# One load and one split for a batch's transposed context, in place of two halves each

## The chip, the cores and the metric

The kernel runs on 1 core of one Trainium2 chip. The time is the device time of the core in microseconds. Before the change it is 464.73 us, the median of 3 runs (464.24 to 465.14).

## What is computed

A cross-attention block with a residual, for 16 batches of 100 text rows and 361 context rows, width 512, 16 heads of 32. The mask is all true.

```
a = layernorm(ctx) * gamma + beta
Q = x @ Wq.T;  K = a @ Wk.T;  V = a @ Wv.T         (16 heads of 32)
attn = softmax(Q @ K.T * 32**-0.5, masked)
out = x + tanh(gate) * ((attn @ V) @ Wo.T)
```

## The kernel before, in words

Each engine has its own hand-written program; semaphores join them. TensorE's products with weights are split products: each operand is kept as a high part rounded to the fast float format (fp32r) and a low part, its rest, and three matmuls (high by high, high by low, low by high; lines 374 to 376) make one product. Layer normalization is folded in: the K and V projections run on the raw transposed context, and the row factors are applied afterwards.

The transposed context of one batch is `cT`, 128 partitions by 4 chunks of 361 columns (1444 columns, 722 KB). There is a single buffer. SyncE's queue loads it (`load_cT`, line 238), ScalarE casts it to the high part (`keep_nT_hi`, line 741), VectorE subtracts the high part from it for the low part (`keep_nT_lo`, line 1135). High and low parts have two buffers each, for even batches nTh and nTl, for odd ones wqh and wql. So a batch's load has to wait for the subtract of the batch before it (`nT_lo`), the cast for the load (`cT_in`) and, for the buffer, for the V projection two batches before (`v_in_psum`). All three work in halves of two chunks (722 columns, 361 KB); batch 0 is split in quarters by `keep_first_nT_hi` and `keep_first_nT_lo`.

The main loop's step b does the scores of batch b, its softmax and value products, the K and V projections of batch b+1, the split of batch b+2 and the load of batch b+3. TensorE's order in a step (line 637) is: scores(b,0), v_projection(b+1,0), probability_sums(b-1), scores(b,1), k_projection(b+1,0) and (b+1,1), scores(b,2), v_projection(b+1,1), scores(b,3), k_projection(b+1,2) and (b+1,3), v_projection(b+1,2), from step 4 on out_projection(b-4), and values(b,0..3). scores(b,g) waits until ScalarE has copied the group before out of PSUM (`s_kept`, keep_scores, line 759); v_projection(n,1) waits for keep_v(n,0) (`v_kept`, lines 500 and 752), which scales V out of the same PSUM bank; values(b,g) waits for the exponentials of its group (line 525).

ScalarE (line 866): in steps 0 to 3 the first half's cast is the first thing of the step, and the second half's stands between keep_scores(b,1) and keep_v(b+1,0). From step 4 on the first half's stands after exponentials(b,0), before keep_scores(b,2), and the second half's between exponentials(b,2) and (b,3). In steps 5 and 7 a batch's statistics (key_means, key_variances) are taken early in the step besides those of another at its end.

VectorE (line 1267): column maxima of the scores (column_maximum), the shift by the row maximum that GpSimd reduces, keep_k (K out of PSUM), add_chunks (sums of probabilities), scale_attn. The first half's subtract stands after keep_k(b+1,0), the second half's after shift(b,3) or keep_k(b+1,3), before add_chunks.

SyncE (line 337) issues, in step b: the reciprocals of batch b-1 out to memory and back as a broadcast (write_recips, spread_recips: one DMA and four), load_cT(b+3,0), load_x, write_std, spread_std(b+2), load_ctx (the context rows for the statistics, waiting for `aggregated`), load_cT(b+3,1), store. The queue issues in order, so what stands behind a wait waits too.

## Time and profile before

| | before |
|---|---|
| runs (3) | median 464.73 us, 464.24 to 465.14 |
| profiled execution | 464.59 us |
| its span | 462.8 us |
| TensorE busy | 457.2 us (99%) |
| VectorE busy | 375.0 us (81%) |
| ScalarE busy | 333.3 us (72%) |
| GpSimd busy | 116.8 us (25%) |
| DMA | 45.12 MB, mean 97 GB/s |

PE is TensorE (PEld its weight loads, which overlap), ACT ScalarE, DVE VectorE, POOL GpSimd, SPq the queue of SyncE that issues the DMAs. The span is that of the recorded instructions; the execution's own time is 1.8 us longer. An idle time in brackets is the engine's gap before the instruction, with what ended it; "issue" is a gap for which the records show no wait. L519 is line 519 of the kernel.

### The profile page before, as it was taken

The page shows a single profiled execution, that of the slowest core. Times are in us where ns is not written, and L with a number is a line of the kernel's source. Part 1 is how long each engine was busy: PE and PEld are TensorE (multiplying, and loading weights), DVE is VectorE, ACT ScalarE, POOL GpSimd, SP SyncE. Part 2 cuts the span into 40 slices and gives each one's busy share as a digit, 9 for nine tenths or more (in the row PEclk, how much of TensorE's full clock was granted, in tenths as well). Part 3 has the DMA queues.
Part 4 walks back from the last instruction along what each step waited for, and adds up shares of the span by engine and source line. Part 5 has one row for each costly group of instructions (what it writes and reads, how often), then busy time and mean ns, then how long its engine had stood idle before and what let it go on. Part 6 is the DMA issues. An engine that isn't in the chain of part 4 may idle for free.

```text
span 462.8 us, 13013 instructions
## 1 busy us (share of the span) xinstructions
PE 457.2 (99%) x5487; PEld 395.3 (85%) x5487; DVE 375.0 (81%) x646; ACT 333.3 (72%) x573; POOL 116.8 (25%) x71
## 2 busy tenths in 40 slices
PE   9999999999999999999999999999999999999997
PEld 8889888888888887888988888888888888889886
DVE  6387979896989799788969787897878597889882
ACT  4563757978797988997979979747576586759650
POOL 0000014151515140232323141313223231425600
PEclk9999999999999999999999999999999999999999
DMA  8987441323232321425043121212122123101101
GB/s 243 322 250 252 129 129 49 102 68 103 67 103 85 103 85 39 151 81 183 22 139 130 58 83 52 89 52 77 62 56 69 44 67 127 53 21 42 38 3 71
DMA packets 31906, 45.12 MB, mean 97 GB/s; under 512 B 5768, under 2 KB 24024, under 8 KB 31848
## 3 DMA queue, kind: packets, MB, share of 16 engines
q1 hardware_dynamic: 31848, 44.29, 30.3%
q8 instruction: 43, 0.70, 0.6%
q14 instruction: 15, 0.12, 0.1%
HBM read 40.24 MB, written 4.02 MB: 96 GB/s over the span
## 4 chain that ended last, share of the span: by engine, by line
PE 86%; DVE 8%; ACT 2%; DMA 1%; SPq 1%; issue 1%; POOL 1%; DVEq 0%; POOLq 0%; ACTq 0%
PE ps_w L374 22%; PE ps_w L375 20%; PE ps_w L376 20%; PE ps_s L519 10%; PE ps_av L539 6%; PE ps_av L552 2%; DMA v_all<-in_xT 1%; DVE maxima L1151 1%; DVE probs L1160 1%; PE ps_s L374 1%; PE ps_s L375 1%; PE ps_s L376 1%; DVE maxima L1155 1%; DVE q_sb L1160 1%; DVE recip_bc L1224 1%
## 5 line engine op out<-in xcount | busy, mean ns | idle before, releaser
L973 POOL PARTITION_ALL_REDUCE maxima<-maxima x64 | 115.7, 1808 | 302.0 <-DVE maxima L1155 302.0
L765 ACT ACTIVATE probs<-ps_s,key_all 128x400 f32<-128x400 f32 x180 | 110.2, 682 | 37.8 <-PE ps_s L519 37.6
L1160 DVE TENSOR_TENSOR probs<-probs,maxima 128x1200 f32<-128x1200 f32 x60 | 83.6, 1394 | 3.4 <-POOL maxima L973 3.4
L772 ACT ACTIVATE probs<-probs 128x1200 f32<-128x1200 f32 x60 | 72.2, 1204 | 19.2 <-DVE probs L1160 19.0
L519 PEld LDWEIGHTS ps_s<-q_sb,kT 32*128 32x128 f32 (+1 forms) x1536 | 46.2, 179 | 15.0 <-issue 14.3
L519 PE MATMUL ps_s<-q_sb,kT 32*128 32x100 f32 (+1 forms) x1536 | 56.9, 277 | 0.0
L1151 DVE TENSOR_TENSOR maxima<-probs 128x400 f32<-128x400 f32 x60 | 36.6, 610 | 19.9 <-ACT probs L765 19.4
L756 ACT ACTIVATE v_all<-ps_w,key_all 128x512 f32<-128x512 f32 (+1 forms) x47 | 32.0, 680 | 23.5 <-PE ps_w L376 23.5
L374 PE MATMUL ps_w<-wqh,wkh 128*128 128x362 f32 x128 | 43.6, 341 | 0.0
L376 PE MATMUL ps_w<-wqh,wkl 128*128 128x362 f32 x128 | 42.3, 331 | 0.0
L375 PE MATMUL ps_w<-wql,wkh 128*128 128x362 f32 x128 | 41.7, 325 | 0.0
L1155 DVE TENSOR_TENSOR maxima<-maxima,probs 128x400 f32<-128x400 f32 x60 | 34.5, 576 | 6.2
L374 PE MATMUL ps_w<-wvh,nTh 128*128 128x512 f32 (+1 forms) x96 | 39.1, 408 | 0.0
L374 PE MATMUL ps_w<-nTh,wkh 128*128 128x362 f32 x112 | 38.2, 342 | 0.0
L375 PE MATMUL ps_w<-wvl,nTh 128*128 128x512 f32 (+1 forms) x96 | 38.0, 396 | 0.0
L376 PE MATMUL ps_w<-wvh,nTl 128*128 128x512 f32 (+1 forms) x96 | 37.8, 394 | 0.0
L374 PE MATMUL ps_w<-wvh,wqh 128*128 128x512 f32 (+1 forms) x92 | 37.6, 409 | 0.1
L375 PE MATMUL ps_w<-nTl,wkh 128*128 128x362 f32 x112 | 36.8, 329 | 0.0
L376 PE MATMUL ps_w<-nTh,wkl 128*128 128x362 f32 x112 | 36.5, 326 | 0.0
L375 PE MATMUL ps_w<-wvl,wqh 128*128 128x512 f32 (+1 forms) x92 | 36.2, 393 | 0.0
L376 PE MATMUL ps_w<-wvh,wql 128*128 128x512 f32 (+1 forms) x92 | 36.1, 392 | 0.0
L1171 DVE TENSOR_TENSOR prob_sums<-prob_sums,probs 128x400 f32<-128x400 f32 x56 | 32.7, 584 | 1.9
(176 smaller groups left out, 945.5 us busy)
## 6 DMA issues: line engine op xcount, KB each, us to landing
cT<-in_ctxT SPq DMA_DIRECT2D x32, 361.0 KB, 3.1
ctx_sb<-in_ctx SPq DMA_DIRECT2D x16, 512.0 KB, 3.9
ctx_sb<-in_ctx SPq DMA_DIRECT2D x16, 210.0 KB, 4.4
std_bc<-std_scratch SPq DMA_DIRECT2D x16, 180.5 KB, 3.2
recip_bc<-recip_scratch SPq DMA_DIRECT2D x56, 50.0 KB, 1.9
v_all<-in_xT SPq DMA_DIRECT2D x3, 800.0 KB, 7.6
x_all<-in_xT SPq DMA_DIRECT2D x12, 200.0 KB, 3.1
out_columns_dram<-x_all SPq DMA_DIRECT2D x12, 200.0 KB, 2.3
```

The lines of the kernel that those rows point to most:

```text
L374: nc.tensor.matmul(dst, wh, mh, start=start, stop=False)
L375: nc.tensor.matmul(dst, wh, ml, start=False, stop=False)
L376: return nc.tensor.matmul(dst, wl, mh, start=False, stop=stop)
L519: last = nc.tensor.matmul(ps_s[0:rows[c], j, c * T:(c + 1) * T], kT[at, b % 2, g, c * P:c * P + rows[c]], q_sb[at, g, b * T:(b + 1) * T], ...
L756: nc.scalar.activation(v_sb[0:rows[c], b % 2, c], v_bank(b, c)[0:rows[c]], ACT.Identity, scale=key_all[0:rows[c], b, 1, c:c + 1]).then_inc ...
L765: nc.scalar.activation(probs_of(b)[:, g, c].rearrange("p (j t) -> p j t", j=HG), ps_s[:, :, c * T:(c + 1) * T], ACT.Identity, bias=key_all ...
L772: nc.scalar.activation(probs_of(b)[:, g], probs_of(b)[:, g], ACT.Exp, scale=scale).then_inc(probs_ready, 1)
L973: nc.gpsimd.partition_all_reduce(rowmax[:, g % 2], colmax[:, g % 2], P, bass.bass_isa.ReduceOp.max).then_inc(rowmax_ready, 1)
L1151: nc.vector.tensor_tensor(colmax[:, g % 2], probs_of(b)[:, g, 0], probs_of(b)[:, g, 1], ALU.max).then_inc(max_partial, 1)
L1155: nc.vector.tensor_tensor(colmax[:, g % 2], colmax[:, g % 2], probs_of(b)[:, g, 2], ALU.max).then_inc(colmax_ready, 1)
L1160: nc.vector.tensor_tensor(probs_of(b)[:, g], probs_of(b)[:, g], rowmax[:, g % 2:g % 2 + 1].to_broadcast([P, SC, GT]), ALU.subtract).then_i ...
L1171: nc.vector.tensor_tensor(prob_sums[:, g], prob_sums[:, g], probs[:, g, 2], ALU.add).then_inc(added, 1)
```

## The change

A batch's transposed context comes in one DMA of 722 KB instead of two of 361 KB, on one semaphore, and each of its two splits is one operation of 1444 columns instead of two of 722. The load stands where the second half's load stood, and waits for the whole subtract of the batch before. The cast stands at the second half's place in steps 0 to 3 and at the first half's place from step 4 on. The subtract stands at the second half's place throughout. Batch 0's quarters stay, and their first waits for the whole load. The semaphores count as before (4 for a batch).

```diff
@@ -180,7 +180,7 @@
         wk_in, wv_in, wo_in = sem("wk_in"), sem("wv_in"), sem("wo_in")
         xT_first = [sem(f"xT_first{k}") for k in range(DC)]
         xT_in = [sem("xT_in0"), sem("xT_in1")]
-        ctx_in, cT_in = [sem("ctx_in0"), sem("ctx_in1")], [sem("cT_in0"), sem("cT_in1")]
+        ctx_in, cT_in = [sem("ctx_in0"), sem("ctx_in1")], sem("cT_in")
         x_in, x_last_in = [sem("x_in0"), sem("x_in1")], sem("x_last_in")
         ones_ready, setup, bg_ready, picks_ready = sem("ones_ready"), sem("setup"), sem("bg_ready"), sem("picks_ready")
         maskT_kept, count_in_psum = sem("maskT_kept"), sem("count_in_psum")
@@ -235,13 +235,11 @@
                              ctx[b, 0:(SC - 1) * P].rearrange("(c p) d -> p c d", p=P)).then_inc(ctx_in[b % 2], 16)
                 sp.dma_start(ctx_sb[0:S_LAST, b % 2, SC - 1], ctx[b, (SC - 1) * P:S]).then_inc(ctx_in[b % 2], 16)
 
-            def load_cT(b, half):
-                k0 = half * DC // 2
+            def load_cT(b):
                 if b >= 1:
 
-                    sp.wait_ge(nT_lo, DC * (b - 1) + k0 + DC // 2)
-                sp.dma_start(cT[:, k0:k0 + DC // 2], ctxT[b, k0 * P:(k0 + DC // 2) * P].rearrange("(k p) s -> p k s", p=P)
-                             ).then_inc(cT_in[half], 16)
+                    sp.wait_ge(nT_lo, DC * b)
+                sp.dma_start(cT[:], ctxT[b].rearrange("(k p) s -> p k s", p=P)).then_inc(cT_in, 16)
 
             def load_xT(i):
                 if i >= 2:
@@ -311,8 +309,7 @@
             load_xT(3)
             sp.dma_start(wv_raw, weights(wvT)).then_inc(wv_in, 16)
             load_ctx(1)
-            load_cT(0, 0)
-            load_cT(0, 1)
+            load_cT(0)
             load_ctx(2)
 
             sp.wait_ge(part_kept, 2)
@@ -323,13 +320,11 @@
             sp.dma_start(wo_raw, weights(woT)).then_inc(wo_in, 16)
             load_ctx(3)
             load_ctx(4)
-            load_cT(1, 0)
-            load_cT(1, 1)
+            load_cT(1)
             write_std(0)
             spread_std(0)
             spread_std(1)
-            load_cT(2, 0)
-            load_cT(2, 1)
+            load_cT(2)
             load_ctx(5)
             load_ctx(6)
 
@@ -338,8 +333,6 @@
                 if 1 <= b < LAST:
                     write_recips(b - 1)
                     spread_recips(b - 1)
-                if b + 3 < B:
-                    load_cT(b + 3, 0)
                 if b >= QB - 1 and b - QB + 1 < PIECES:
                     load_x(b - QB + 1)
                 for i, (_, _, at) in enumerate(NORM_GROUPS):
@@ -352,7 +345,7 @@
                     load_ctx(next_ctx)
                     next_ctx += 1
                 if b + 3 < B:
-                    load_cT(b + 3, 1)
+                    load_cT(b + 3)
                 if b == B - 4:
 
                     sp.wait_ge(aggregated, B)
@@ -733,21 +726,19 @@
                 nc.scalar.copy(std_rows[0:n * SC], bank[0:n * SC, 0:P]).then_inc(std_kept, 1)
 
             def keep_first_nT_hi(k):
-                if k % 2 == 0:
-                    act.wait_ge(cT_in[k // 2], 16)
+                if k == 0:
+                    act.wait_ge(cT_in, 16)
                 act.wait_ge(xT_used, DC * (QN - 1) + k + 1)
                 nc.scalar.copy(nT_h[0][:, k, 0:S], cT[:, k]).then_inc(nT_hi, 1)
 
-            def keep_nT_hi(b, half):
-                act.wait_ge(cT_in[half], 16 * b + 16)
-                if half == 0:
-                    if b == 1:
-                        act.wait_ge(xT_used, DC * QN)
-                    else:
-
-                        act.wait_ge(v_in_psum, SC * (b - 1))
-                at = slice(half * DC // 2, (half + 1) * DC // 2)
-                nc.scalar.copy(nT_h[b % 2][:, at, 0:S], cT[:, at]).then_inc(nT_hi, DC // 2)
+            def keep_nT_hi(b):
+                act.wait_ge(cT_in, 16 * b + 16)
+                if b == 1:
+                    act.wait_ge(xT_used, DC * QN)
+                else:
+
+                    act.wait_ge(v_in_psum, SC * (b - 1))
+                nc.scalar.copy(nT_h[b % 2][:, :, 0:S], cT[:]).then_inc(nT_hi, DC)
 
             def keep_v(b, c):
                 if c == 0:
@@ -853,8 +844,7 @@
             keep_std(0, ps_w[:, 0])
             split_centred_hi(1, 3)
             act.wait_ge(mask_bias_ready, 1)
-            keep_nT_hi(1, 0)
-            keep_nT_hi(1, 1)
+            keep_nT_hi(1)
             act.wait_ge(gate_ready, 1)
             act.wait_ge(wo_in, 16)
             for k in range(DC):
@@ -867,12 +857,11 @@
                 n = b + 1
                 if b < QB:
                     taken = [s for s in range(B) if STATS_STEP[s] == b]
-                    keep_nT_hi(b + 2, 0)
                     keep_scores(b, 0)
                     if b >= 1:
                         keep_attn(b - 1)
                     keep_scores(b, 1)
-                    keep_nT_hi(b + 2, 1)
+                    keep_nT_hi(b + 2)
                     keep_v(n, 0)
                     for s in taken[:-1]:
                         key_means(s)
@@ -902,7 +891,7 @@
                     for s in taken[:-1]:
                         key_means(s)
                     exponentials(b, 0)
-                    keep_nT_hi(b + 2, 0)
+                    keep_nT_hi(b + 2)
                     keep_scores(b, 2)
                     for i, (_, _, at) in enumerate(NORM_GROUPS):
                         if i >= 1 and at == b - 1:
@@ -918,7 +907,6 @@
                     for s in taken[-1:]:
                         key_means(s)
                     exponentials(b, 2)
-                    keep_nT_hi(b + 2, 1)
                     exponentials(b, 3)
                     keep_v(n, 2)
                     for s in taken[-1:]:
@@ -1132,11 +1120,10 @@
                 nc.vector.tensor_tensor(nT_l[0][:, k, 0:S], cT[:, k], nT_h[0][:, k, 0:S],
                                         ALU.subtract).then_inc(nT_lo, 1)
 
-            def keep_nT_lo(b, half):
-                at = slice(half * DC // 2, (half + 1) * DC // 2)
-                dve.wait_ge(nT_hi, DC * b + (half + 1) * DC // 2)
-                nc.vector.tensor_tensor(nT_l[b % 2][:, at, 0:S], cT[:, at], nT_h[b % 2][:, at, 0:S],
-                                        ALU.subtract).then_inc(nT_lo, DC // 2)
+            def keep_nT_lo(b):
+                dve.wait_ge(nT_hi, DC * (b + 1))
+                nc.vector.tensor_tensor(nT_l[b % 2][:, :, 0:S], cT[:], nT_h[b % 2][:, :, 0:S],
+                                        ALU.subtract).then_inc(nT_lo, DC)
 
             def keep_k(b, g):
                 if g == 0:
@@ -1251,8 +1238,7 @@
             nc.vector.tensor_reduce(kv_bias[:].rearrange("p i g -> p (i g)"),
                                     bias_bank.rearrange("p (k a) -> p a k", k=DC), mybir.AxisListType.X,
                                     ALU.add).then_inc(bias_ready, 1)
-            keep_nT_lo(1, 0)
-            keep_nT_lo(1, 1)
+            keep_nT_lo(1)
             dve.wait_ge(bias_ready, 1)
             for g in range(G):
                 keep_k(0, g)
@@ -1273,7 +1259,6 @@
                     column_maximum(b, 1)
                     shift(b, 0)
                     keep_k(n, 0)
-                    keep_nT_lo(b + 2, 0)
                     shift(b, 1)
                     column_maximum(b, 2)
                     if b >= 1:
@@ -1286,7 +1271,7 @@
                     add_chunks(b, 1)
                     shift(b, 3)
                     keep_k(n, 3)
-                    keep_nT_lo(b + 2, 1)
+                    keep_nT_lo(b + 2)
                     add_chunks(b, 2)
                     if b < LAST - 2:
                         add_chunks(b, 3)
@@ -1303,7 +1288,6 @@
                     shift(b, 0)
                     column_maximum(b, 1)
                     keep_k(n, 0)
-                    keep_nT_lo(b + 2, 0)
                     keep_k(n, 1)
                     shift(b, 1)
                     add_chunks(b, 0)
@@ -1321,7 +1305,7 @@
                         for g in range(G):
                             split_attn_lo(b // QB - 1, g)
                     shift(b, 3)
-                    keep_nT_lo(b + 2, 1)
+                    keep_nT_lo(b + 2)
                     add_chunks(b, 1)
                     add_chunks(b, 2)
                     for i, (_, _, at) in enumerate(NORM_GROUPS):
```

## Rows read from the trace of the kernel before

**Rows 1.** The page, busy times: engine, us, share of the span, instructions.

```profile
PE 457.2 (99%) x5487; PEld 395.3 (85%) x5487; DVE 375.0 (81%) x646; ACT 333.3 (72%) x573; POOL 116.8 (25%) x71
```

**Rows 2.** Waits of TensorE, the two longest: line, waited for, total, times, longest.

```profile
PE ps_s L380 <- DVE ones L1039: 1.0, 1, 1.0
PE ps_av L552 <- DVE prob_sums L1171: 0.6, 1, 0.6
```

**Rows 3.** Instructions on the tile cT: count, ns min/median/max, first and last start.

```profile
L750 ACT CAST wqh<-cT x16: 779/784/800, 50.6 to 404.5; 128x722 fp32r<-128x722 f32 x16
L1138 DVE TENSOR_TENSOR wql<-cT,wqh x16: 904/914/1061, 51.5 to 406.1; 128x722 fp32r<-128x722 f32 x16
L739 ACT CAST nTh<-cT x4: 495/496/496, 37.4 to 44.8; 128x361 fp32r<-128x361 f32 x4
L1132 DVE TENSOR_TENSOR nTl<-cT,nTh x4: 530/537/539, 41.4 to 45.3; 128x361 fp32r<-128x361 f32 x4
```

**Rows 4.** Timeline of step 7 (start us, us, instruction): ScalarE, then TensorE.

```profile
242.90 1.82 ACT L765 ACTIVATE probs<-ps_s,key_all 128x400 f32<-128x400 f32 x3
...
245.25 0.89 PE L519 MATMUL ps_s<-q_sb,kT 32*128 32x100 f32 x24
```

**Rows 5.** Timeline of VectorE, end of step 7.

```profile
255.21 0.91 DVE L1138 TENSOR_TENSOR wql<-cT,wqh 128x722 fp32r<-128x722 f32 x1 [0.72 <-ACT wqh L750]
```

**Rows 6.** Timeline of SyncE's queue, steps 1 and 2.

```profile
86.85 0.39 SPq L243 DMA_DIRECT2D cT<-in_ctxT  x1
...
109.83 0.48 SPq L236 DMA_DIRECT2D ctx_sb<-in_ctx  x1
110.35 0.39 SPq L243 DMA_DIRECT2D cT<-in_ctxT  x1
113.59 0.34 SPq L271 DMA_DIRECT2D recip_scratch<-recips  x1
116.90 1.71 SPq L280 DMA_DIRECT2D recip_bc<-recip_scratch  x4
```

**Rows 7.** DMA issues (KB, us to landing): at 86.85, then at 109.83 and 110.35.

```profile
cT<-in_ctxT SPq DMA_DIRECT2D x1, 361.0 KB, 4.4
...
ctx_sb<-in_ctx SPq DMA_DIRECT2D x1, 210.0 KB, 4.4
cT<-in_ctxT SPq DMA_DIRECT2D x1, 361.0 KB, 4.9
```

**Rows 8.** Timeline of ScalarE, step 2.

```profile
115.36 0.80 ACT L750 CAST nTh<-cT 128x722 fp32r<-128x722 f32 x1 [0.52 <-DMA cT<-in_ctxT]
116.06 0.68 ACT L756 ACTIVATE v_all<-ps_w,key_all 128x512 f32<-128x512 f32 x1
```

**Rows 9.** Timeline of TensorE: first matmul of v_projection(n,1), steps 1 and 2.

```profile
94.46 0.50 PE L374 MATMUL ps_w<-wvh,nTh 128*128 128x512 f32 x1
...
117.82 0.50 PE L374 MATMUL ps_w<-wvh,wqh 128*128 128x512 f32 x1
```

**Rows 10.** Step 4: issue on SyncE's queue, its landing (us), ScalarE's timeline.

```profile
157.15 0.39 SPq L243 DMA_DIRECT2D cT<-in_ctxT  x1
...
cT<-in_ctxT SPq DMA_DIRECT2D x1, 361.0 KB, 5.0
...
162.96 0.78 ACT L750 CAST nTh<-cT 128x722 fp32r<-128x722 f32 x1
164.77 1.84 ACT L765 ACTIVATE probs<-ps_s,key_all 128x400 f32<-128x400 f32 x3 [1.02 <-PE ps_s L519]
```

**Rows 11.** Reciprocals: landing of all write and read DMAs; scale_attn in step 2.

```profile
DMA to landing us min/median/max: 1.5/1.9/3.3
...
120.74 0.57 DVE L1186 TENSOR_TENSOR attn_all<-attn_all,recip_bc 128x400 f32<-128x400 f32 x1
```

**Rows 12.** Timeline of step 2's end: value products' weight loads; ScalarE's last exponential.

```profile
128.52 2.06 PEld L539 LDWEIGHTS ps_av<-probs,v_all 128*32 128x32 f32 x96 [0.38 <-issue]
...
128.81 1.19 ACT L772 ACTIVATE probs<-probs 128x1200 f32<-128x1200 f32 x1
```

## The prediction, made before any run of the changed kernel

> **What bounds the kernel now.** I read the page's busy times first. TensorE is busy 457.2 us of the 462.8 us span [rows 1], so a change elsewhere counts only where it makes TensorE wait or ends a wait. Next the waits of TensorE: the view lists four, of which the longest are 1.0 us at the very start and 0.6 us at one sum of probabilities, and none is on the context's splits [rows 2]. There is nothing on TensorE to win from a shorter VectorE or ScalarE; the question is which semaphore that TensorE passes today on time comes late. I call "step b" the pass of the main loop that does the scores of batch b.
>
> **The splits themselves.** A ScalarE half takes 0.78 us, a quarter 0.496 us [rows 3]: 361 columns more cost 0.29 us, so one cast of 1444 columns takes 0.78 + 2 x 0.29 = 1.36 us. VectorE: 0.91 and 0.537 us give 0.375 per 361 columns and 1.66 us. ScalarE thus saves about 0.2 us a batch and VectorE 0.16 us; the cover over both is TensorE's full step, so I count 0.
>
> **Where the cast moves.** Up to batch 3 the whole cast stands where the second half's did, after the second group of scores; ScalarE no longer casts before the first group. From step 4 on the whole stands in the first half's place, before the third group's scores: these come 1.36 - 0.78 = 0.58 us later. In a plain step ScalarE has an idle gap there: it waits over 1 us for TensorE. In steps 5 and 7, where two batches' statistics are taken, it has none: in step 7 the three score operations start at 242.90, right behind the cast, and end at 244.72, and TensorE's fourth scores, which need them, start at 245.25 [rows 4]. With 0.58 us more they end at 245.30; with 0.1 us for the semaphore TensorE is held 0.15 us. Two such steps: **+0.3 us** (0 to 0.6; a gain is excluded, since the cast in front of these scores only gets longer).
>
> **VectorE.** The subtract leaves the middle of the step and is one of 1.66 us at the second half's place. From step 4 on that half now waits for ScalarE (0.72 us in step 7, start 255.21) [rows 5]; this wait goes, since the cast is long done, and it takes as much room as the longer operation adds (0.75 us): add_chunks stands where it stood. Up to batch 3 it is 0.75 us later, before sums that TensorE reads over 2 us later. Count 0, to 0.2.
>
> **SyncE's queue.** load_cT(b+3, 0), which waited for the first subtract of the step, goes; what stood behind it (load_x, write_std, spread_std) has its own waits later in the step, so nothing is gained or lost. The whole load stands at the second half's place, behind the context rows' loads, which wait for ScalarE's statistics. In steps 0 to 6 those set its issue: 86.85 in step 1, 110.35 in step 2 [rows 6]. So half of the data that today arrive a step ahead now start there, with only some 7.5 us to go until TensorE needs what is behind the cast.
>
> **The load's landing is the term that counts.** In step 2 the half issued at 110.35 lands 4.9 us later, at 115.25, and the 210 KB of context rows before it 4.4 us after 109.83, at 114.23 [rows 6, 7]. The half thus holds the engines 1.0 us, and the second 361 KB, queued behind it, put the landing at 116.25. Bounds: 0.9 us to 1.3 us more. The Trainium skill (DMA: Bandwidth & Descriptors, Anatomy of one DMA) fits a fixed 2.0 us plus bytes at 436 GB/s, for another issuing path; by its rate the addition would be an estimated 0.85 us and the sum below 0.15 us smaller.
>
> ScalarE already waits for this half today: it idles 0.52 us and casts at 115.36, then scales V (keep_v) from 116.06 to 116.74, and TensorE starts the next V projection, which overwrites that PSUM bank and waits for keep_v, at 117.82 [rows 8, 9]. After the change: landing 116.25, cast 116.36, keep_v 1.27 us later at 117.63, its end at 118.31. With 0.1 us for the semaphore TensorE starts at 118.4 to 118.5 instead of 117.82: **+0.65 us** (0.5 to 0.95 by the bounds of the landing). This is a true stall: nothing else on TensorE's queue can go ahead.
>
> Step 1: the half lands 4.4 us after 86.85, at 91.25; one us more is 92.25, keep_v ends at 94.31 and TensorE wants it at 94.46 [rows 6, 7, 9]. Held by 0.05 us at most, so 0, with 0.3 as the upper bound. Step 3 repeats step 1's distances: 0 to 0.3. Step 0 has its load long before. From step 4 on the cast comes later in the step, after the first exponentials. The closest is step 4: the half issued at 157.15 lands 5.0 us later, at 162.15, and today's first cast, of the other half, starts at 162.96 [rows 10]. One us more is 163.15; the cast would wait 0.3 us and end at 164.6, just before the third group's scores, which wait for TensorE until 164.77 [rows 10]: 0, to 0.2. The loads of batches 0 and 1 lie under the weights' work.
>
> **The reciprocals' round trip** shares the DMA engines. In step 2 the write issued at 113.59 is followed by its read only at 116.90, 3.3 us on; the four reads take 1.71 us to issue and land 1.9 us after the last, about 120.1; VectorE's scale_attn needs them at 120.74 [rows 6, 11]. One us more on the cT load can put this at 121.1, 0.4 us late, inside the 0.65 us by which TensorE is already late. The shortest write took 1.5 us [rows 11], and most do; I count 0. Its upper bound is 1.0 us in each of steps 1 to 3, because the margin further on is thin: in step 2 the values begin at 128.52, their last quarter at about 130.2, and ScalarE's last exponential for it ends at 130.00 [rows 12].
>
> **Sum.** 0.65 (step 2) + 0.3 (steps 5 and 7) = +0.95 us. The profiled execution's 464.59 us (span 462.8 and 1.8 around it) becomes 465.54; the median of the runs is 0.14 us above the profiled one, so I forecast **465.7 us**. This case's own range is 465.1 to 466.3.
>
> **The rivals.**
> (a) Covered after all: the merged load lands no later than the half did, or TensorE's wait leaves room that the rows hide. For it: the DMA engines are idle most of the step, and one DMA less is issued. Against it: ScalarE already waits 0.52 us for this half [rows 8]. Time 464.6 to 465.0, no change. Chance 0.17.
> (b) The round trip decides: the longer cT load holds back the reciprocals in steps 1 to 3, scale_attn stalls VectorE, and through the shifts and exponentials the last values of the batch. For it: the 3.3 us of the write in step 2. It decides once the reads land more than about 1 us later than now. Price 0.7 us in each of three steps, less what step 2 already loses: 465.7 + 1.4 = 467.1. Chance 0.25.
> (c) Faster: the gap ahead of the value products (0.38 us on the weight loads, put down to issue [rows 12]) is in truth a wait on the last exponential, which from step 4 on no longer has a cast before it. If a third of it, 0.1 us, is open to gain in each of 10 steps, that is 1.0 us of 464.6: 463.6. It decides if the gap moves with ScalarE. Against it: the last exponential is needed only by the last quarter of the values, 1.7 us behind the gap. Chance 0.05.
> (d) The change doesn't do what it says: the 1444-column operations run no cheaper than two halves (1.57 and 1.82 us), or a longer form is slower by column. On the critical place of step 2 that is 0.2 us more: 465.9, and 0.2 us more in steps 5 and 7 each, 466.3. Chance 0.03.
> The forecast itself: 0.5.
> A rule against this change: the Trainium skill (Perfetto Trace Analysis, DMA Optimizations) says that splitting DMAs may let some start sooner when the engines are generally idle. By that rule the two halves were right and merging costs time, of which the price is that of the step-2 sum.
>
> **How the numbers follow.** About 0.2% (0.93 us) is what a measurement of this kernel can tell from no change: slower begins at 465.66, faster ends at 463.80. The forecast lies on the border, so its 0.5 is split, 0.25 and 0.25. Slower: 0.25 + (b) 0.25 + (d) 0.02 = 0.52. Same: 0.25 + (a) 0.17 = 0.42. Faster: (c), 0.06 with rounding. The range leaves out (c) and what lies above (b)'s middle: 464.4 to 467.3.
>
> **What would show it.** In the profile after: 16 issues of cT (722 KB) in place of 32, in step 2 landing near 6 us; ScalarE idle before the cast by 1 us or more in steps 1 to 3, put down to the cT load; the first V-projection matmul of step 2 with a gap of about 0.65 us before it, put down to keep_v (L756) or "issue"; fourth scores of steps 5 and 7 held by 0.15 us; casts of 1.36 us, subtracts of 1.66 us; no VectorE wait on the cast from step 4 on. I am wrong if TensorE's rows in steps 1 to 3 keep their distances (then (a)), if step 1 and step 3 also grow by 0.5 us or more with scale_attn waiting for recip_bc (then (b)), or if the steps from 4 on get shorter (then (c)).

## The result, and the profile after

The changed kernel takes 466.49 us (median of 5 runs, 466.02 to 467.08) and the kernel before 464.73 us (also 5 runs, 464.24 to 465.14): ratio 1.0041, 95% interval 1.0028 to 1.0054. It is **slower by 0.4%**, 1.8 us. The forecast was 465.7 us in a range of 464.4 to 467.3, with slower as the likeliest sign. The profiled execution took 466.02 us (span 464.3), against 464.59 (462.8) before: 1.43 us more. It is the fastest of its five, so 0.3 us of the medians' difference are not in this trace.

The page's busy times of the changed kernel, and its row for the load of cT (count, size, median us from issue to landing), to be held against [rows 1, 7]:

```profile
span 464.3 us, 12936 instructions
PE 457.2 (98%) x5487; PEld 395.1 (85%) x5487; DVE 371.5 (80%) x631; ACT 332.4 (72%) x558; POOL 117.1 (25%) x71
...
cT<-in_ctxT SPq DMA_DIRECT2D x16, 722.0 KB, 5.6
```

TensorE's busy time has not moved from 457.2 us; VectorE has lost 3.5 us and ScalarE 0.9. So the 1.5 us of span are time in which TensorE stood still. The waits of TensorE in the changed kernel (engine, line and its tile, what it waited for: us in total, times, longest) have a row at the top that has no counterpart before the change [rows 2]:

```profile
PE ps_w L367 <- ACT v_all L747: 1.1, 2, 0.5
PE ps_s L373 <- DVE ones L1027: 1.0, 1, 1.0
PE ps_av L545 <- DVE prob_sums L1158: 0.6, 1, 0.6
```

The lines have moved: L374 is now L367, L519 is L512, L750 is L741 (the cast), L756 is L747 (keep_v), L1138 is L1125 (the subtract), L1151 is L1138 (a column maximum), L1194 is L1181 (attn_split). Where the two waits are, one sees when each group of TensorE's work starts in both timelines. Nearly all groups keep their distance; the distance changes only here. The last column is the lag's change, that is, the difference between the two starts less the same difference for the group before. The start and the tail are differences that come and go between executions (see the end):

```
group of TensorE                        before   after   change of the lag
setup and first projections              14.18   14.31   +0.13
step 1, v_projection(2,1)                94.46   94.62   +0.04
step 2, v_projection(3,1)               117.82  118.57   +0.59
step 3, v_projection(4,1)               141.27  142.62   +0.61
step 4, out_projection(0)               175.79  176.61   -0.52
step 5, fourth scores                   194.06  195.02   +0.13
step 7, fourth scores                   245.25  246.36   +0.13
tail (three places)                                      -0.18, +0.15, +0.35
```

The loads behind these stalls, for [rows 6, 7]. First the rows of the DMA view of the changed kernel for the cT issues of steps 1, 2 and 3, each in its own window (the last number is the time from issue to landing, us), then the same issues in SyncE's timeline (start, duration, operation):

```profile
cT<-in_ctxT SPq DMA_DIRECT2D x1, 722.0 KB, 5.6
...
cT<-in_ctxT SPq DMA_DIRECT2D x1, 722.0 KB, 6.0
...
cT<-in_ctxT SPq DMA_DIRECT2D x1, 722.0 KB, 6.1
```

```profile
86.97 0.39 SPq L242 DMA_DIRECT2D cT<-in_ctxT  x1
...
110.51 0.39 SPq L242 DMA_DIRECT2D cT<-in_ctxT  x1
...
134.43 0.39 SPq L242 DMA_DIRECT2D cT<-in_ctxT  x1
```

And the chain that hangs on them, ScalarE's cast and keep_v and TensorE's first matmul behind it in steps 2 and 3, for [rows 8, 9]; the brackets are the idle time ahead of an instruction:

```profile
116.53 1.40 ACT L741 CAST nTh<-cT 128x1444 fp32r<-128x1444 f32 x1 [1.54 <-issue]
117.84 0.68 ACT L747 ACTIVATE v_all<-ps_w,key_all 128x512 f32<-128x512 f32 x1
118.57 0.50 PE L367 MATMUL ps_w<-wvh,wqh 128*128 128x512 f32 x1 [0.52 <-ACT v_all L747]
...
140.58 1.40 ACT L741 CAST wqh<-cT 128x1444 fp32r<-128x1444 f32 x1 [1.69 <-issue]
141.89 0.68 ACT L747 ACTIVATE v_all<-ps_w,key_all 128x512 f32<-128x512 f32 x1
142.62 0.50 PE L367 MATMUL ps_w<-wvh,nTh 128*128 128x512 f32 x1 [0.53 <-ACT v_all L747]
```

Read it from the load: issued at 110.51, landed 6.0 us later at 116.51; the cast starts at 116.53 though its gap is put down to "issue"; keep_v, which scales V out of the PSUM bank that TensorE wants, starts 1.3 us behind the cast's start, and TensorE 0.05 us after its end. In step 3 the same with 134.43 + 6.1 = 140.53. The wait is named after keep_v, but the late thing is the load: ScalarE stood idle 1.5 and 1.7 us ahead of the cast.

### The profile page after: what moved, and what is told of

It is laid out like the page before. It is cut to its first block, busy times and chain, and to the rows that moved or that the text cites. A ratio compares the mean times of both kernels' runs of the same rounds, so it can differ in the third digit from the quotient of the medians.

```text
span 464.3 us, 12936 instructions
## 1 busy us (share of the span) xinstructions
PE 457.2 (98%) x5487; PEld 395.1 (85%) x5487; DVE 371.5 (80%) x631; ACT 332.4 (72%) x558; POOL 117.1 (25%) x71
## 4 chain that ended last, share of the span: by engine, by line
PE 74%; DVE 9%; ACT 8%; DMA 4%; issue 3%; SPq 1%; POOL 1%; DVEq 0%; ACTq 0%; POOLq 0%
PE ps_w L367 18%; PE ps_w L368 16%; PE ps_w L369 16%; PE ps_s L512 9%; PE ps_av L532 5%; DMA cT<-in_ctxT 3%; ACT probs L756 2%; DVE probs L1147 2%; PE ps_av L545 2%; ACT probs L763 1%; DVE maxima L1138 1%; ACT ctx_sb L786 1%; ACT ctx_sb L770 1%; DVE maxima L1142 1%; PE ps_s L367 1%
## 5 line engine op out<-in xcount | busy, mean ns | idle before, releaser
L756 ACT ACTIVATE probs<-ps_s,key_all 128x400 f32<-128x400 f32 x180 | 110.0, 681 | 28.1 <-PE ps_s L512 28.0
L512 PEld LDWEIGHTS ps_s<-q_sb,kT 32*128 32x128 f32 (+1 forms) x1536 | 46.1, 179 | 15.3 <-issue 13.6
L512 PE MATMUL ps_s<-q_sb,kT 32*128 32x100 f32 (+1 forms) x1536 | 56.9, 277 | 0.1
L1138 DVE TENSOR_TENSOR maxima<-probs 128x400 f32<-128x400 f32 x60 | 35.4, 590 | 22.7 <-ACT probs L756 22.5
L747 ACT ACTIVATE v_all<-ps_w,key_all 128x512 f32<-128x512 f32 (+1 forms) x47 | 32.0, 680 | 24.4 <-PE ps_w L369 24.4
L367 PE MATMUL ps_w<-wqh,wkh 128*128 128x362 f32 x128 | 43.6, 341 | 0.0
L367 PE MATMUL ps_w<-wvh,nTh 128*128 128x512 f32 (+1 forms) x96 | 39.1, 408 | 0.5 <-ACT v_all L747 0.5
L1132 DVE SCALAR_TENSOR_TENSOR kT<-std_bc,kv_bias,ps_w 128x361 f32<-128x361 f32 x60 | 34.3, 588 | 5.1 <-PE ps_w L369 5.1
L367 PE MATMUL ps_w<-nTh,wkh 128*128 128x362 f32 x112 | 38.3, 342 | 0.0
L367 PE MATMUL ps_w<-wvh,wqh 128*128 128x512 f32 (+1 forms) x92 | 37.7, 409 | 0.6 <-ACT v_all L747 0.5
```

Of the source, the lines that this page charges most:

```text
L367: nc.tensor.matmul(dst, wh, mh, start=start, stop=False)
L512: last = nc.tensor.matmul(ps_s[0:rows[c], j, c * T:(c + 1) * T], kT[at, b % 2, g, c * P:c * P + rows[c]], q_sb[at, g, b * T:(b + 1) * T], ...
L747: nc.scalar.activation(v_sb[0:rows[c], b % 2, c], v_bank(b, c)[0:rows[c]], ACT.Identity, scale=key_all[0:rows[c], b, 1, c:c + 1]).then_inc ...
L756: nc.scalar.activation(probs_of(b)[:, g, c].rearrange("p (j t) -> p j t", j=HG), ps_s[:, :, c * T:(c + 1) * T], ACT.Identity, bias=key_all ...
L1132: nc.vector.scalar_tensor_tensor(kT[:, b % 2, g, 0:S], std_bc[:, b % 2, 0:S], k_bias[:, g:g + 1], k_bank(b, g)[:, 0:S], ALU.mult, ALU.add) ...
L1138: nc.vector.tensor_tensor(colmax[:, g % 2], probs_of(b)[:, g, 0], probs_of(b)[:, g, 1], ALU.max).then_inc(max_partial, 1)
```

## The experiments

All ratios are against the kernel before, measured beside it on the same chip. There were three such sets of runs, with medians of the kernel before of 464.89 us (the first four experiments), 464.92 us (the next four) and 464.62 us (the split in two operations and the second run of the moved subtract). A figure called a lag is worked out as in the table above, against the kernel before.

**The changed kernel again**, unedited.

> The changed kernel once more, unedited, with a second profile. Theory T (the merged load lands about 1 us later, and with it the cast, keep_v and the V projection behind keep_v in steps 2 and 3): 466.5 us, and the first matmul of v_projection(n,1) in steps 2 and 3 again about 0.6 us late each. Rival N (the 0.6 us of step 3 was chance in one execution's landing): step 3 about 0 here, the landing there near 5.4 us in place of 6.1.

Measured: 466.28 us (465.18 to 468.04, 12 runs), ratio 1.0034 (1.0022 to 1.0046). The landings of steps 1 to 3, and TensorE's matmuls behind keep_v in steps 1 and 2:

```profile
cT<-in_ctxT SPq DMA_DIRECT2D x1, 722.0 KB, 6.1
...
cT<-in_ctxT SPq DMA_DIRECT2D x1, 722.0 KB, 6.7
...
cT<-in_ctxT SPq DMA_DIRECT2D x1, 722.0 KB, 5.5
```

```profile
95.01 0.49 PE L367 MATMUL ps_w<-wvh,nTh 128*128 128x512 f32 x1 [0.52 <-ACT v_all L747]
...
119.70 0.49 PE L367 MATMUL ps_w<-wvh,wqh 128*128 128x512 f32 x1 [1.24 <-ACT v_all L747]
```

Lag: step 1 +0.59, step 2 +1.32, step 3 0, step 4 -0.54, steps 5 and 7 +0.14 each. So which of the three steps stalls, and how much, is an outcome of the execution: the same program's same load lands 5.5 to 6.7 us after its issue, and TensorE's stall follows it. Step 4 and the fourth scores come out alike in both traces. The runs of this kernel spread over 2.9 us, those of the kernel before over 1.3 us.

**keep_v ahead of the cast** in steps 0 to 3. The load stays where it is.

```diff
                     keep_scores(b, 1)
-                    keep_nT_hi(b + 2)
                     keep_v(n, 0)
+                    keep_nT_hi(b + 2)
```

> In steps 0 to 3 ScalarE scales V (keep_v(b+1,0)) before the whole cast instead of after it; loads and reciprocals untouched. Theory T: TensorE no longer waits for keep_v, steps 2 and 3 lose their 0.6 us each: 1.2 us under the changed kernel, 465.3 us. Rival R (the longer load holds back the reciprocals' round trip, and through scale_attn the values): nothing changes, 466.5 us. The cast then ends just ahead of the third group's scores, so a new delay of up to 0.3 us per step there is possible.

Measured: 465.45 us (464.72 to 466.39, 11 runs), ratio 1.0013 (1.0004 to 1.0022). In step 2 keep_v now runs as soon as its V projection is there, and the cast, as late as ever, holds only what is behind it:

```profile
114.39 0.69 ACT L747 ACTIVATE v_all<-ps_w,key_all 128x512 f32<-128x512 f32 x1
...
116.09 1.41 ACT L741 CAST nTh<-cT 128x1444 fp32r<-128x1444 f32 x1 [1.01 <-issue]
117.63 1.84 ACT L756 ACTIVATE probs<-ps_s,key_all 128x400 f32<-128x400 f32 x3
```

No wait on keep_v is left, and the load lands as late as before (5.4, 6.0 and 5.4 us). The stall of steps 1 to 3 thus goes through keep_v's place behind the cast. What stays of it is +0.16 us up to the first scores of step 3, nearly all of it at step 2's value products. The trace is of the fastest of the eleven runs; its landings are at the short end, and why the median is still 0.46 us above that of the next experiment is not in it and stays open.

**The load ahead of the context rows.** The cast and keep_v stay where they are.

```diff
+                if b + 3 < B:
+                    load_cT(b + 3)
                 while next_ctx < B and STATS_STEP[next_ctx - 2] <= b:
                     load_ctx(next_ctx)
                     next_ctx += 1
-                if b + 3 < B:
-                    load_cT(b + 3)
```

> SyncE issues the whole cT load before the context rows' loads of the step instead of after them; the splits untouched. In steps 0 to 3 it can then go some 3 us earlier, at the end of VectorE's subtract. Theory T: the load lands at least 2 us earlier, the cast no longer waits, steps 2 and 3 lose their 0.6 us each: 465.3 us. Rival R also expects a gain here, with scale_attn earlier. Rival O (the cost is that of the long operations and their places, not of the load): 466.5 us, unchanged.

Measured: 464.99 us (464.24 to 465.31, 11 runs), ratio 1.0002 (0.9994 to 1.0011). The queue, the landing in step 2, and ScalarE:

```profile
107.20 0.40 SPq L242 DMA_DIRECT2D cT<-in_ctxT  x1
```

```profile
cT<-in_ctxT SPq DMA_DIRECT2D x1, 722.0 KB, 4.8
```

```profile
114.48 1.41 ACT L741 CAST nTh<-cT 128x1444 fp32r<-128x1444 f32 x1
115.78 0.70 ACT L747 ACTIVATE v_all<-ps_w,key_all 128x512 f32<-128x512 f32 x1
```

The load is issued 3.3 us sooner and lands at 112.0, the cast has no idle time before it, and TensorE no wait in steps 1 to 3. This takes the whole loss of the change away (1.3 us of the median against the changed kernel again). The changed kernel's other differences stay in this trace: -0.50 at step 4, +0.14 and +0.15 at steps 5 and 7. So the loss is the place of the load in the queue: a load of one piece makes TensorE wait for nothing where it has the time to land.

**Two loads back to back** at the late place, with the whole splits: only the number of DMAs differs from the changed kernel.

```diff
-                sp.dma_start(cT[:], ctxT[b]...).then_inc(cT_in, 16)
+                for k0 in (0, DC // 2):
+                    sp.dma_start(cT[:, k0:k0 + DC // 2], ...).then_inc(cT_in, 16)
...
-                act.wait_ge(cT_in, 16 * b + 16)
+                act.wait_ge(cT_in, 32 * b + 32)
```

> The load again in two halves of 361 KB, but issued back to back at the late place; both splits stay whole. Theory T (the late place costs, not the size of one DMA): within 0.3 us of the changed kernel, 466.5 us, step 2 and 3 late as there. Rival D (one large DMA is what lands late): steps 2 and 3 are again on time, 465.3 us.

Measured: 466.60 us (466.08 to 467.30, 5 runs), ratio 1.0036 (1.0024 to 1.0048). That is the changed kernel's ratio within the intervals. Lag: step 1 +0.11, step 2 +1.12, step 3 +0.58. One DMA of 722 KB or two of 361 KB that both have to land: the same stall. It is the bytes behind the context rows that count, not the merging.

**More bytes ahead of the load**: the changed kernel with a copy of 256 KB from memory to memory, which nobody reads, just before the cT load. The edit acts in SyncE's passes b = 1 to 3, whose loads are awaited one step later than the expectation names them: its stalls are in steps 2 to 4.

```diff
+                if 1 <= b <= 3:
+                    if b >= 2:
+                        sp.wait_ge(spare_in, 16 * (b - 1))
+                    sp.dma_start(spare, ctx[b, 0:P]).then_inc(spare_in, 16)
                 if b + 3 < B:
                     load_cT(b + 3)
```

> The changed kernel, and in steps 1 to 3 SyncE issues a copy of 256 KB of context rows to a scratch in memory, read by nobody, just before the cT load. Theory T: the load is issued 0.4 us later and lands 0.6 us or more later still, so that TensorE is late by about 1.0 us more in each of the three steps: 466.4 + 3 = 469.4 us (468.5 to 471). Rival O (the cost is in the operations, not in the landing): 466.4 us.

Measured: 471.08 us (469.48 to 474.24, 6 runs), ratio 1.0137 (1.0111 to 1.0162), just above the upper end of the 468.5 to 471 us expected. In step 2 the load lands 7.0 us after an issue that is 0.9 us later, and:

```profile
118.39 1.40 ACT L748 CAST nTh<-cT 128x1444 fp32r<-128x1444 f32 x1 [3.21 <-issue]
```

```profile
120.43 0.50 PE L374 MATMUL ps_w<-wvh,wqh 128*128 128x512 f32 x1 [2.19 <-ACT v_all L754]
121.89 0.63 PE L375 MATMUL ps_w<-wvl,wqh 128*128 128x512 f32 x1
122.32 0.63 PE L376 MATMUL ps_w<-wvh,wql 128*128 128x512 f32 x1
```

Lag: step 2 +2.26, step 3 +1.38, and in step 4 +1.24 ahead of its scores, where the wait is for the exponentials. The direction holds, but there is a second cost that the expectation did not have: behind the 2.19 us of standing still come V-projection matmuls that follow each other by 0.43 us, where the kernel before has 0.23 us. The lag grows by another 1.58 us up to the next scores. The windows of that stretch (busy time and count of each engine; the third number from the end is the granted clock as a share of full speed) show why, and the last row is the same window in the unedited run, whose wait had been 1.24 us:

```profile
120.00:122.00 2.00, 1.57 (x5) 1.25 (x6) 0.44 (x1) 2.00 (x5) 0.00 (x0) 0.73 0.38 113
122.00:123.00 1.00, 1.00 (x4) 0.81 (x3) 0.90 (x3) 1.00 (x2) 0.00 (x0) 0.50 0.36 104
123.00:124.00 1.00, 1.00 (x3) 0.74 (x3) 1.00 (x3) 0.19 (x1) 0.90 (x1) 0.50 0.00 0
...
125.00:126.00 1.00, 1.00 (x26) 0.90 (x26) 0.05 (x1) 0.77 (x2) 0.00 (x0) 1.00 0.00 0
```

```profile
120.00:122.00 2.00, 2.00 (x10) 1.62 (x9) 1.26 (x3) 2.00 (x4) 0.00 (x0) 1.00 0.32 110
```

The clock is still at 2.4 GHz (1.00) while TensorE stands still and in the first 0.4 us after it has resumed at 120.43. It falls to 1.2 GHz (0.50) at about 120.9, with TensorE at work, stays there until about 124.3, and the window from 125 on has 1.00 again. Behind the waits of step 3 (lag +1.38) and step 4 (+1.24) of the same trace the windows show 1.00 throughout.

**The cast of steps 5 and 7 later**, on the kernel with the load first.

```diff
                     exponentials(b, 0)
-                    keep_nT_hi(b + 2)
+                    if b not in (5, 7):
+                        keep_nT_hi(b + 2)
...
                     exponentials(b, 2)
+                    if b in (5, 7):
+                        keep_nT_hi(b + 2)
                     exponentials(b, 3)
```

> As c_load_first, and in steps 5 and 7 alone the whole cast stands between the third and the fourth exponential instead of ahead of the third group's scores. Theory T: the 0.14 us hold of the fourth scores in steps 5 and 7 goes (2 x 0.14 = 0.28 us), 464.7 us, the lowest so far and still within a measurement of the kernel before. Rival P (those holds come from something else than the longer cast): both holds stay, 465.0 us.

Measured: 464.97 us (464.09 to 465.24, 11 runs), ratio 1.0000 (0.9991 to 1.0009), as with the load first alone. The holds of 0.14 and 0.15 us before the fourth scores are gone, so the cast was their cause. But the value products of the same two steps now wait for the last exponential, and what follows comes 0.10 us later each. So little of the expected 0.28 us is left, and the median shows none of it:

```profile
PEld ps_av L532 <- ACT probs L763: 0.5, 2, 0.3
```

**The whole subtract in the middle of step 4**, on the kernel with the load first.

```diff
                     keep_k(n, 0)
+                    if b == QB:
+                        keep_nT_lo(b + 2)
...
                     shift(b, 3)
-                    keep_nT_lo(b + 2)
+                    if b != QB:
+                        keep_nT_lo(b + 2)
```

> As c_load_first, and in step 4 alone VectorE's whole subtract stands in the middle of the step again (after keep_k(b+1,0)). Theory V (the 0.5 us that TensorE gains in step 4 comes from VectorE, which without a subtract in the middle reaches the split of the attention earlier, for which the output projection waits): the output projection of step 4 starts at least 0.5 us later than in c_load_first, with the longer subtract up to 1.5 us later; 465.5 to 466.5 us. Rival C (the 0.5 us comes from ScalarE's fewer casts or from the loads): no change, 465.0 us.

Measured: 466.06 us (465.73 to 467.31, 5 runs), ratio 1.0032 (1.0020 to 1.0044). VectorE stands behind the cast, then the long subtract; TensorE waits for the attention's split operand:

```profile
164.36 1.66 DVE L1125 TENSOR_TENSOR nTl<-cT,nTh 128x1444 fp32r<-128x1444 f32 x1 [0.96 <-ACT nTh L741]
```

```profile
PE ps_w L367 <- DVE attn_split L1181: 1.3, 1, 1.3
```

Lag at step 4's output projection: +0.88 in place of -0.50. So in step 4 the output projection waits for VectorE, and the place of the subtract decides for how long.

**The kernel before, with step 4's first subtract moved** to just ahead of its second: the part of the change that paid, alone. It ran twice.

```diff
                     keep_k(n, 0)
-                    keep_nT_lo(b + 2, 0)
+                    if b != QB:
+                        keep_nT_lo(b + 2, 0)
...
                     shift(b, 3)
+                    if b == QB:
+                        keep_nT_lo(b + 2, 0)
                     keep_nT_lo(b + 2, 1)
```

> The kernel before, and in step 4 alone the first half's subtract moved from the middle of the step to just ahead of the second half's. Theory V: the output projection of step 4 starts 0.5 us earlier, 464.3 us against 464.8. Rival C: no change, 464.8 us.

> j_before_sub_4 once more, for its interval: by theory V the output projection of step 4 is again 0.5 us early, and the ratio to the kernel before is 0.999 (464.4 us against 464.9); if the first result was chance, 1.000.

Measured: 464.62 us (463.65 to 465.19, 11 runs), ratio 0.9992 (0.9984 to 1.0001), and 464.30 us (463.69 to 464.75, 11 runs), ratio 0.9991 (0.9982 to 0.9999). Lag at step 4's output projection: -0.54 and -0.50. VectorE and GpSimd in step 4 of the kernel before (first fence VectorE, second GpSimd):

```profile
163.85 1.39 DVE L1138 TENSOR_TENSOR nTl<-cT,nTh 128x722 fp32r<-128x722 f32 x1 [0.36 <-ACT nTh L750]
...
169.83 1.11 DVE L1151 TENSOR_TENSOR maxima<-probs 128x400 f32<-128x400 f32 x1
...
175.01 2.27 DVE L1194 SCALAR_TENSOR_TENSOR attn_split<-attn_all,kv_bias,attn_split 128x400 fp32r<-128x400 f32 x4
```

```profile
163.62 1.47 POOL L973 PARTITION_ALL_REDUCE maxima<-maxima  x1 [3.25 <-DVE maxima L1155]
169.61 1.51 POOL L973 PARTITION_ALL_REDUCE maxima<-maxima  x1 [4.53 <-DVE maxima L1155]
```

and in the first of the two edited runs:

```profile
169.66 0.58 DVE L1151 TENSOR_TENSOR maxima<-probs 128x400 f32<-128x400 f32 x1 [0.57 <-ACT probs L765]
...
174.31 2.27 DVE L1194 SCALAR_TENSOR_TENSOR attn_split<-attn_all,kv_bias,attn_split 128x400 fp32r<-128x400 f32 x4
```

```profile
168.91 1.51 POOL L973 PARTITION_ALL_REDUCE maxima<-maxima  x1 [4.00 <-DVE maxima L1155]
```

The subtract in the middle of the step waits 0.36 us for the cast and takes 1.39 us, where such a half takes 0.91 [rows 3]; it starts 0.23 us after one of GpSimd's all-reduces. That makes the column maximum eight operations on start 0.22 us after the next all-reduce, and take 1.11 in place of 0.57 us. Without the subtract there, neither happens, VectorE waits for ScalarE again, and attn_split comes 0.7 us earlier (0.2 of it from the start of the execution). The medians gain 0.3 us, the traces 0.5; by the runs' intervals the gain is at the edge of what can be told. It is the only version here that measured below the kernel before.

**Each split as two operations** of 722 columns back to back, on the kernel with the load first.

```diff
-                nc.scalar.copy(nT_h[b % 2][:, :, 0:S], cT[:]).then_inc(nT_hi, DC)
+                for at in (slice(0, DC // 2), slice(DC // 2, DC)):
+                    nc.scalar.copy(nT_h[b % 2][:, at, 0:S], cT[:, at]).then_inc(nT_hi, DC // 2)
```

(and the subtract likewise).

> As c_load_first, with each cast and each subtract of a batch as two operations of 722 columns back to back at the place of the one of 1444. Two casts take 0.69 + 0.78 = 1.47 us where one takes 1.39, two subtracts 0.82 + 0.91 = 1.73 where one takes 1.66. Theory T (place and landing decide, the size of an operation is worth under 0.1 us each): the holds of steps 5 and 7 grow from 0.14 to about 0.2 us, in all +0.1 us or less: 465.0 us, as c_load_first. Rival M (one operation in place of two is worth its full 0.15 to 0.2 us a batch): 465.0 + 13 x 0.15 = 467 us.

Measured: 465.65 us (464.40 to 466.43, 10 runs), ratio 1.0022 (1.0012 to 1.0031), more than had been expected. ScalarE's pair in step 5, against 1.39 us for the one cast:

```profile
190.92 1.48 ACT L742 CAST wqh<-cT 128x722 fp32r<-128x722 f32 x2
```

The fourth scores of steps 5 and 7 are held 0.23 and 0.24 us in place of 0.14 and 0.15, which fits the 0.09 us. The rest is in step 4, whose gain is 0.15 instead of 0.50 us:

```profile
168.62 0.58 DVE L1144 TENSOR_TENSOR maxima<-maxima,probs 128x400 f32<-128x400 f32 x1 [0.45 <-DVE maxima L1140]
...
169.86 0.96 DVE L1140 TENSOR_TENSOR maxima<-probs 128x400 f32<-128x400 f32 x1 [0.18 <-ACT probs L757]
```

Here too a column maximum starts just behind an all-reduce (0.37 us, it began at 169.49) and is longer by 0.39 us. Why the maximum before it stood 0.45 us and so made the all-reduce late is open; I made no run for it, and with one trace it may be this execution's. So 0.2 us are the price of the second operations; the other 0.35 us of the trace are this late maximum, whose origin is open. The ratio is 0.9 us above that of the load first (1.0022 against 1.0002), the trace 0.5 us, and the median cannot be divided between them. Rival M's 467 us were not reached.

## Why the prediction was right, and where it was wrong

**What bounds the kernel: right.** TensorE's busy time is 457.2 us before and after, and the change is in its waits. The equality to the tenth is chance: the repeated run has 457.4 us, the load first 457.0.

**Step 2 (+0.65): right in its mechanism**, and in its size in the one trace. Measured 0.59 us, landing at 116.51 (forecast 116.25), the cast at 116.53 (116.36), keep_v at 117.84 (117.63), TensorE at 118.57 (118.4 to 118.5). The path is shown by two edits: keep_v ahead of the cast, and the load ahead of the rows, each end it. What the working did not have is that 6.0 us is one value out of many: the second trace had 6.7 us and a stall of 1.32, above the forecast's bound of 0.95, and the two loads back to back had 1.12. So the close agreement of the first trace is partly luck.

**Steps 1 and 3 (0, with 0.3 as the upper bound): this is the step that failed.** Its term is the 1.0 us added to the half's landing of 4.4 us. Measured landings were 5.6 and 6.1 us in one execution and 6.1 and 5.5 in the other: 1.1 to 1.7 us more, not 1.0, and stalls of 0.04 and 0.61, then 0.59 and 0. With no room behind the load, each tenth of the landing is a tenth of stall, so the term should have been taken over a spread of landings: the three steps together cost 1.24 us in one trace and 1.91 in the other, against 0.65. The rate behind the 1.0 us was read from a half that itself stood behind the rows in the queue, and the bounds of 0.9 and 1.3 us were too narrow. The Trainium skill (DMA: Bandwidth & Descriptors, Anatomy of one DMA) would add an estimated 0.85 us for these bytes by a rate fitted on DMAs that GpSimd issues; neither trace of the changed kernel has so little.

**Step 4 and VectorE (0): wrong by a gain of 0.5 us.** The prediction looked there for the cast's start alone, and costed the leaving of the mid-step subtract at nothing because TensorE's step covers VectorE. In step 4 it doesn't: the output projection waits for attn_split, which VectorE makes. The view of the waits that [rows 2] quote lists this wait in its third row, behind the two that are shown there; the prediction looked in the list for the context's splits and so passed over it. First that row, then the matmul, both of the kernel before:

```profile
PE ps_w L374 <- DVE attn_split L1194: 0.4, 1, 0.4
...
175.79 0.42 PE L374 MATMUL ps_w<-attn_split,woh 128*128 128x400 f32 x1 [0.39 <-DVE attn_split L1194]
```

The edit of the kernel before shows the cause of the gain: the subtract in the middle of the step.

**Steps 5 and 7 (+0.15 each): right**, measured 0.13 and 0.13, and the later cast showed the cause. Casts of 1.39 to 1.40 us (1.36) and subtracts of 1.66 (1.66) are as costed. From step 4 on VectorE no longer waits for a cast.

**The sum.** By the trace +1.24 (steps 1 to 3), -0.52 (step 4), +0.26 (steps 5 and 7) and +0.45 of start and tail make +1.43, where +0.95 was forecast: two errors of opposite sign, so that the total looks better than its parts. The medians differ by 1.76 us, and by 1.39 us in the repetition. The measured 466.49 us lies above the forecast's own range of 465.1 to 466.3; the stated range holds it only because it was widened for rival (b), whose mechanism did not occur. That much of being right was luck.

**The rivals.** (a) covered after all: fell in both traces of the changed kernel, but it holds as soon as the load goes first. (b) the reciprocals' round trip: fell as the cause. In steps 1 to 3 their write was followed by its read after 2.3, 3.6 and 2.9 us, yet scale_attn shows no wait for them in any of the three; here in step 2:

```profile
120.87 0.57 DVE L1173 TENSOR_TENSOR attn_all<-attn_all,recip_bc 128x400 f32<-128x400 f32 x1
```

Its time (467.1) was nearer in the end than its mechanism. (c) a gap of the value products that closes: no step got shorter in that way; the one gain was another. (d) long operations no cheaper: fell, one cast saves 0.09 us on two back to back and one subtract 0.07. The prediction had 0.2 and 0.16, because it added two full durations, while rows of back-to-back operations overlap: the cast of [rows 8] starts at 115.36 and takes 0.80 us, and keep_v starts at 116.06. The rule of the Trainium skill (Perfetto Trace Analysis, DMA Optimizations), that a DMA in smaller pieces may let some start sooner, agrees in its direction, with a limit: the two loads at the late place stalled like the one. It is the earlier start of the first half that had paid, not the splitting.

## What to carry to other kernels

When two transfers are merged, the question is not their number but which of the two places in the queue the whole takes: put it where the whole, at its worst landing and not at one trace's, is there in time, as ahead of the context rows here. Where an in-order engine handles a load and, behind it, a result for which the bounding engine waits, swapping them takes the bounding engine out of the load's way; here it gave back 0.8 us of 1.4, less than the earlier load did. And in a step where a short wait stands before the bounding engine's work, count every operation of the engine that it waits for, even where TensorE is 98% busy over the span.

## What the runs showed of the hardware

**The same DMA's landing varies** in the same program: the 722 KB behind the context rows took 5.5 to 6.7 us in steps 1 to 3 of two executions. Issued ahead of the rows they took 4.3 to 5.1 us in the same steps of one execution; over all 16 loads the median is 4.5 us there and 5.6 us in the changed kernel.

**TensorE's clock fell after a stall**: TensorE stood still for 2.19 us and had worked again for about 0.5 us when the granted clock went to 1.2 GHz (from about 120.9 to 124.3); that cost 1.58 us besides the stall. Behind 1.24 us it stayed at 2.4 GHz.

**VectorE is slow beside the start of a GpSimd all-reduce.** In the kernel before, the seven of VectorE's operations on SBUF tiles alone that the timeline shows to start 0.1 to 0.3 us after a partition_all_reduce begins take 0.4 to 0.65 us longer than their like, and the changed kernel's four do too; those that read K out of PSUM and start as near (three and five) do not. The slowed column maxima end at the same time after the all-reduce's start whenever they began: those that start 0.11, 0.21 and (in the split in two operations) 0.37 us behind it take 1.22, 1.11 and 0.96 us, so that each ends at 1.33 us. I saw this in the timelines and made no edit for it but the moved subtract. The Trainium skill (Perfetto Trace Analysis, Optimizing Scalar/DVE Operations) says that GpSimd and VectorE share a read port of SBUF; the rows fit that, but don't prove it.

**The start and the tail** differ by -0.3 to +0.6 us at the first projections (the table above has +0.13) and by -0.1 to +0.5 us over the tail, in kernels whose edits don't touch them; that is why the terms above are read from lags in the middle, and why an edit worth 0.3 us needs its medians and its trace together.
